# An experts' stage rebuilt: two-round routing, coefficients by broadcast DMA, weighting on GpSimd

## The chip, the cores and the metric

The kernel runs on one core of a Trainium2 chip. The metric is the device time of an execution in microseconds (us). Engines: TensorE (PE, with its weight loads PEld), VectorE (DVE), ScalarE (ACT), GpSimd (POOL) and SyncE (SP), which issues the DMA transfers here.

## The reference

Two residual layers over x (16 batches of 128 tokens, width 128), all in float32. The first is a mixture of experts with 8 experts of width 64, of which each token takes its best two, and a shared expert of width 128:

```python
logits = (x @ wt.T + repeat(g @ wg.T)) / 2
scores = softmax(logits); topk_w, topk_idx = top_k(scores, 2)
topk_w = topk_w / (topk_w.sum(-1) + 1e-20)
y = sum over the two chosen e of topk_w * ((leaky(x @ w_gate[e]) * (x @ w_up[e])) @ w_down[e])
y = y + (leaky(x @ sw_gate) * (x @ sw_up)) @ sw_down
x = x + y
```

The second is an attention layer (16 heads of 64, one shared key and value head, a null key and value, unit-length queries and keys, a bias by relative position from a small network of two hidden layers, causal mask), with a normalisation before and one behind: `x = x + ln(softmax(q k + bias) v @ Wout)`. The change leaves its code as it is, apart from two scale factors named below.

## The kernel before

All engines are programmed by hand: each has its list of instructions in order, and semaphores tie them. The 16 batches form four groups q of 512 tokens. The experts' 512 hidden columns and the shared expert's 128 make five chunks c of 128 columns; chunk 4 is the shared one.

**Front.** SyncE issues all loads in one queue: constants, the router, the tokens by group, then the weights `wg`, `wu`, `wd` whole, then those of the attention, all before anything is waited for. TensorE transposes the tokens of each group (line 306), ScalarE copies them to `xT`, and `logits` (line 294) makes a matmul of 8 columns per batch. VectorE computes the two layers of the position network (`layer`, lines 1061 to 1071), then the routing for all 16 batches at once (lines 1094 to 1121, arrays of 128 columns), splits the coefficients into three bf16 parts (to line 1125), which TensorE transposes by batch (line 381) and ScalarE copies to `cT`.

**Experts.** For each group and chunk TensorE makes `gate_up`: two matmuls of 512 columns (lines 336 and 339; in float32 each is two records), then `coefficients` (line 345), a matmul that spreads the two experts' coefficients over the 128 partitions, and `down` (line 357) of an earlier chunk, four matmuls of eight records that add up in `Y`, ahead of which line 355 fills `Y` with zeros at the start of a group. ScalarE scales the gate by 0.01 (line 726). VectorE takes the maximum with the gate (`leaky`, 1134), multiplies by the up part (`gated`, 1151) and by the coefficients (`weighted`, 1142). While group q runs, VectorE adds the residual of group q-1 and starts its normalisation, with GpSimd for the squares (1632) and the scaling (1638). GpSimd's other work there is the mask (1615) and two products for the null key and value.

**Attention.** TensorE waits for all experts' passes and for the bias table `biasr`, which goes through a DRAM scratch (lines 256 and 261), and starts with `normalised_T(0)` (line 568). `queries(0)` (line 482) waits for the residual of the last group, which VectorE does after `null_query_weights` (line 1416).

The order on TensorE after the first group:

```python
for q in range(1, NG):
    for c in range(MC):
        gate_up(q, c)
        if c < EC:
            coefficients(q, c)
        if c >= 2:
            down(q, c - 2)
        else:
            down(q - 1, c + 3)
```

Of the kernel before, what the change touches and what calls it, by code (L numbers as in the profile page):

```python
# [7 lines left out]
F32 = mybir.dt.float32  # L8
# [12 lines left out]
MC = EC + 1  # L21
GB = 4
# [16 lines left out]
C_FIRST, C_LAST = slice(0, C_FLIP), slice(C_FLIP, CONST)  # L39
# [3 lines left out]
def build(nc, a, out):  # L43
    ctx = ExitStack()
    with ctx:
# [6 lines left out]
        def sem(name):  # L52
# [7 lines left out]
        rank = const[:, C_RANK:C_RANK + B * E].rearrange("p (b e) -> p b e", e=E)  # L60
        pos = const[:, C_POS:C_POS + 1]
        identb = sb("identb", [128, 128], BF16)
        esel = sb("esel", [3 * E, EC, 128], BF16)
        eself = sb("eself", [3 * E, EC, 128])
        ones = sb("ones", [128, 128])
# [14 lines left out]
        wtT = sb("wtT", [128, E])  # L80
        wgT = sb("wgT", [D, E])
        condT = sb("condT", [D, B])
        gl = sb("gl", [B, B, E])
# [7 lines left out]
        frs = sb("frs", [128, D])  # L91
# [26 lines left out]
        cp = sb("cp", [128, B, 3, E], BF16)  # L118
        cT = sb("cT", [3 * E, B * T], BF16)

        gs = sb("gs", [128, MC, GT])
        hub = sb("hub", [128, 2, GT])
        hh = sb("hh", [128, MC, GT])

        q2 = sb("q2", [128, NH, D])
        kvs = sb("kvs", [128, 2, NH + 2 * D])
        fro = sb("fro", [128, 8])
# [34 lines left out]
        scratch = nc.dram_tensor("relbias_scratch", (NH, REL), F32, kind="Internal").ap()  # L162


        l_pos, l_route, l_moe, l_att, l_mask = (sem(n) for n in (
            "l_pos", "l_route", "l_moe", "l_att", "l_mask"))
        l_rows, l_late = sem("l_rows"), sem("l_late")
        l_x = [sem(f"l_x{g}") for g in range(NG)]
        d_rel, d_bias, d_out = sem("d_rel"), sem("d_bias"), sem("d_out")

        one = {n: sem(n) for n in (
            "p_wt", "p_gl", "p_xT", "p_lg", "p_cT", "p_h1T", "p_h1", "p_h2T", "p_rel", "p_relT", "p_nvw",
            "p_bias", "p_xnT", "a_e1", "a_r1", "a_exp", "a_nk", "a_bias", "a_xT", "a_cT", "a_xnT", "a_hT",
            "a_relT", "a_wo", "g_nvblk", "g_nk", "v_fror", "v_nkrow", "v_wt", "v_gld", "v_d", "v_cp", "v_hs",
            "v_hg", "v_hT", "v_relT", "v_nk", "v_nvw", "v_wkvn", "v_lnp", "v_ones", "v_fro", "p_fro",
            "a_fro", "g_mask", "v_onesb")}
        v_set = sem("v_set")

        m_gate, m_up, m_cb, m_d, m_lk, m_hu, m_h, m_x1, m_st, m_sq, m_vr, m_sd, m_nt, m_xn = (sem(n) for n in (
            "m_gate", "m_up", "m_cb", "m_d", "m_lk", "m_hu", "m_h", "m_x1", "m_st", "m_sq", "m_vr", "m_sd", "m_nt",  # L180
            "m_xn"))
# [38 lines left out]
        def _(sp):  # L220
            def load(dst, src, s):
                sp.dma_start(dst, src).then_inc(s, 16)

            load(const[:, C_FIRST], a["c_const"][:, C_FIRST], l_route)
            load(router[:], a["p_router"], l_route)
            load(cond[:], a["cond_64"], l_route)
            for g in range(NG):
                load(xa[:, g * GB:(g + 1) * GB, :], a["x"][g * GB:(g + 1) * GB].rearrange("b t h -> t b h"), l_x[g])
                if g == 1:
                    early = slice(0, 3 * H)  # L230
                    load(rows[:, early], a["p_rows"][:, early].to_broadcast([128, 3 * H]), l_rows)
# [3 lines left out]
            for dst, ex, sh in ((wg, "L0_cond_w_gate", "L0_cond_sw_gate"), (wu, "L0_cond_w_up", "L0_cond_sw_up")):  # L235
                load(dst[:, 0:EC, :].rearrange("p c (e m) -> p (c e) m", m=M), a[ex].rearrange("e h m -> h e m"), l_moe)
                load(dst[:, EC, :], a[sh], l_moe)
            load(eself[:], a["c_esel"], l_moe)
            load(w2[:], a["L1_cond_w2"], l_late)
            load(const[:, C_LAST], a["c_const"][:, C_LAST], l_late)  # L240
            load(wd[:, 0:EC, :], a["L0_cond_w_down"].rearrange("(c e) m h -> (e m) c h", e=2), l_moe)
            load(wd[:, EC, :], a["L0_cond_sw_down"], l_moe)
# [9 lines left out]
            for r in range(2):  # L252
                load(masku[D * r:D * r + 1], a["mask"].rearrange("(o b) t -> o b t", o=1), l_mask)
# [16 lines left out]
        L_ROUTE, L_POS, L_LATE, L_MOE, L_ATT = 16 * 3, 16 * 2, 16 * 2, 16 * 7, 16 * 10  # L270

        GATE, UP = (bk[1], bk[2], bk[1], bk[2], bk[0]), (bk[3], bk[4], bk[3], bk[4], bq[:, 1, :])
        CB, Y = bk[5], bq[:, 0, :]

        def filled(q, c):


            return c + 2 if q == 0 and c in (2, 3) else MC * q + c + 1

        @block.tensor
        def _(pe):
# [7 lines left out]
            def logits(g):  # L291
                pe.wait_ge(one["a_xT"], g + 1)
                for b in range(g * GB, (g + 1) * GB):
                    last = mm(bk[5][:, b * E:(b + 1) * E], xT[:, b * T:(b + 1) * T], wtT[:], start=False,
                              stop=(b == B - 1), skip_group_check=True)
                if g == NG - 1:
                    last.then_inc(one["p_lg"], 1)


            pe.wait_ge(one["v_wt"], 3)  # L300
            mm(bk[0][0:B, 64:64 + E], condT[:], wgT[:], start=True, stop=True).then_inc(one["p_gl"], 1)

            for g in range(NG):
                pe.wait_ge(l_x[g], 16)
                for i in range(GB):
                    last = tr(bk[1 + g][:, i * T:(i + 1) * T], xa[:, g * GB + i, :], ident)
                last.then_inc(one["p_xT"], 1)
                if g == 0:
                    pe.wait_ge(one["v_gld"], 1)
                    pe.wait_ge(one["v_ones"], 1)  # L310
                    mm(bk[5][:, 0:B * E], ones[0:B, :], gl[:].rearrange("p b e -> p (b e)"), start=True, stop=False,
                       skip_group_check=True)
                else:
                    if g == 3:

                        pe.wait_ge(one["v_hT"], 1)
                        pe.wait_ge(l_pos, L_POS)
                        mm(bk[0][:, 0:H], phT[:], w1[:], start=True, stop=True).then_inc(one["p_h1"], 1)
                    logits(g - 1)
                if g == 2:  # L320
                    pe.wait_ge(one["v_hs"], 1)
                    tr(bk[0][:, 0:H], ph[:, 0, :], ident).then_inc(one["p_h1T"], 1)
            logits(NG - 1)


            def gate_up(q, c):

                x_q = xT[:, q * GT:(q + 1) * GT]
                first = q == 0
                if c in (2, 3):  # L330
                    read = MC * q + c - 1
                elif not first:
                    read = MC * q if c == EC else MC * q - 2 + c
                if c in (2, 3) or not first:
                    pe.wait_ge(m_lk, read)
                mm(GATE[c][:], wg[:, c, :], x_q, start=True, stop=True).then_inc(m_gate, 1)  # L336
                if c in (2, 3) or not first:
                    pe.wait_ge(m_hu, read)
                mm(UP[c][:], wu[:, c, :], x_q, start=True, stop=True).then_inc(m_up, 1)  # L339

            def coefficients(q, c):

                if c > 0 or q > 0:
                    pe.wait_ge(m_h, EC * q + c)
                mm(CB[:], esel[:, c, :], cT[:, q * GT:(q + 1) * GT], start=True, stop=True).then_inc(m_cb, 1)

# [1485 lines left out]
```

## Time and profile before

| | us |
|---|---|
| median of 3 runs (range) | 339.98 (339.98 to 341.94) |
| profiled execution | 339.65 |
| its span, first to last instruction | 337.9 |
| busy in the span: TensorE / VectorE / ScalarE / GpSimd | 300.1 / 267.6 / 216.4 / 123.4 |
| first down projection (line 357) | 34.81 |
| first transpose of normalised tokens (line 568) | 88.20 |

The span is read in stages: the loads and the routing up to the first down projection, the experts up to line 568, then the attention. Start times are counted from the span's start. A busy TensorE is not TensorE at its peak, since its matmuls are pipelined.

### The profile page before, as it was taken

The page shows a single profiled execution, that of the slowest core. Times are in us where ns is not written, and L with a number is a line of the kernel's source. Part 1 is how long each engine was busy: PE and PEld are TensorE (multiplying, and loading weights), DVE is VectorE, ACT ScalarE, POOL GpSimd, SP SyncE. Part 2 cuts the span into 40 slices and gives each one's busy share as a digit, 9 for nine tenths or more (in the row PEclk, how much of TensorE's full clock was granted, in tenths as well). Part 3 has the DMA queues.
Part 4 walks back from the last instruction along what each step waited for, and adds up shares of the span by engine and source line. Part 5 has one row for each costly group of instructions (what it writes and reads, how often), then busy time and mean ns, then how long its engine had stood idle before and what let it go on. Part 6 is the DMA issues. An engine that isn't in the chain of part 4 may idle for free.

```text
span 337.9 us, 7450 instructions
## 1 busy us (share of the span) xinstructions
PE 300.1 (89%) x2013; PEld 199.2 (59%) x2013; DVE 267.6 (79%) x1174; ACT 216.4 (64%) x845; POOL 123.4 (37%) x255
## 2 busy tenths in 40 slices
PE   4896999999995979889999999999999999999762
PEld 4842555455663657557576675675756757667532
DVE  2698788879867696779989889898898998989730
ACT  2333222221469395878878988889897887888841
POOL 0040302011202224263553544636445355345652
PEclk9999999999998789999999999999999999999997
DMA  6923000000000000000000000000000000000000
GB/s 176 239 65 102 27 0 0 2 0 2 2 0 0 3 0 3 1 17 2 10 2 11 9 2 9 3 9 11 2 10 8 4 8 3 9 3 8 4 9 16
DMA packets 12545, 6.64 MB, mean 20 GB/s; under 512 B 3494, under 2 KB 12222, under 8 KB 12504
## 3 DMA queue, kind: packets, MB, share of 16 engines
q1 hardware_dynamic: 12504, 6.17, 6.9%
q8 instruction: 16, 0.26, 0.3%
q14 instruction: 25, 0.20, 0.2%
HBM read 5.10 MB, written 1.06 MB: 18 GB/s over the span
## 4 chain that ended last, share of the span: by engine, by line
PE 53%; ACT 18%; DVE 15%; issue 8%; POOL 2%; DMA 2%; SPq 1%; POOLq 0%; ACTq 0%; DVEq 0%
ACT pr L770 11%; PE bk L530 10%; PE bk L452 6%; PE bk L438 6%; PE bq L357 5%; PE bq L501 5%; PE bk L336 4%; DVE nm L1262 3%; PE bk L339 3%; ACT q L800 3%; ACT oT L817 3%; PE bk L470 2%; DVE ssb L1251 2%; PE bq L482 2%; PE bk L531 2%
## 5 line engine op out<-in xcount | busy, mean ns | idle before, releaser
L770 ACT ACTIVATE pr<-ssb,nm 128x128 f32<-128x128 f32 x256 | 98.9, 388 | 7.7 <-DVE nm L1262 7.7
L1670 POOL TENSOR_TENSOR pr<-pr,rden 128x512 f32<-128x512 f32 x64 | 66.6, 1041 | 66.1 <-DVE rden L1280 66.1
L1251 DVE CUSTOM_DVE_ANT_0 ssb<-bk,bias 128x128 f32<-128x128 f32 x256 | 58.5, 285 | 11.8 <-PE bk L438 11.8
L1288 DVE COPY pT<-bk 128x512 f32<-128x512 f32 x64 | 43.7, 683 | 7.7 <-PE bk L452 7.3
L770 ACT ACTIVATION_READ_ACCUMULATOR pr<-ssb,nm 128x1 f32 x256 | 48.1, 188 | 0.0
L452 PE MATMUL bk<-const,pr 128*128 128x128 f32 x256 | 41.2, 285 | 5.7 <-POOL pr L1670 3.9
L452 PEld LDWEIGHTS bk<-const,pr 128*128 128x128 f32 x256 | 28.3, 143 | 23.1 <-POOL pr L1670 15.1
L470 PE MATMUL bk<-pT,kvs 128*64 128x256 f32 x256 | 35.6, 399 | 2.8 <-issue 1.8
L438 PE MATMUL bk<-kT,qT 64*128 64x128 f32 x512 | 37.2, 285 | 0.0
L726 ACT ACTIVATE gs<-bk 128x512 f32<-128x512 f32 x20 | 11.9, 594 | 38.0 <-PE bk L336 38.0
L530 PE MATMUL bk<-wo,oT 128*128 128x128 f32 x256 | 33.9, 288 | 2.3 <-ACT anT L826 1.1
L438 PEld LDWEIGHTS bk<-kT,qT 64*128 64x128 f32 x512 | 31.1, 187 | 7.2 <-issue 7.2
L530 PEld LDWEIGHTS bk<-wo,oT 128*128 128x128 f32 x256 | 31.2, 199 | 5.5 <-issue 5.5
L482 PE MATMUL bq<-wq,xT 128*128 128x512 f32 x64 | 31.0, 601 | 0.0
L862 ACT ACTIVATE qT<-bq 128x512 f32<-128x512 f32 x32 | 18.9, 590 | 12.4 <-PE bq L501 12.4
L1649 POOL TENSOR_TENSOR pnd<-nm,nnl 128x8 f32<-128x8 f32 x32 | 6.5, 204 | 46.5 <-issue 27.1
L470 PEld LDWEIGHTS bk<-pT,kvs 128*64 128x64 f32 x256 | 16.2, 138 | 11.8 <-issue 4.4
L1295 DVE TENSOR_REDUCE ss<-q 128x8 f32<-128x512 f32 x32 | 21.8, 681 | 1.4 <-ACT q L800 1.3
L357 PEld LDWEIGHTS bq<-wd,hh 128*128 128x128 f32 x160 | 19.4, 191 | 5.3 <-issue 5.3
L357 PE MATMUL bq<-wd,hh 128*128 128x128 f32 x160 | 22.1, 284 | 0.0
L800 ACT ACTIVATE q<-bq 128x512 f32<-128x512 f32 x32 | 18.6, 581 | 4.7 <-PE bq L482 4.7
L1271 DVE TENSOR_TENSOR den<-rsum,pn 128x4 f32<-128x4 f32 x64 | 13.1, 205 | 10.2 <-ACT pn L782 8.7
(205 smaller groups left out, 528.7 us busy)
## 6 DMA issues: line engine op xcount, KB each, us to landing
xa<-in_x SPq DMA_DIRECT2D x4, 256.0 KB, 4.4
biasr<-relbias_scratch SPq DMA_DIRECT2D x4, 256.0 KB, 4.0
out<-ores SPq DMA_DIRECT2D x16, 64.0 KB, 1.6
wq<-in_L_cond_Wq SPq DMA_DIRECT2D x1, 512.0 KB, 4.0
wo<-in_L_cond_Wout SPq DMA_DIRECT2D x1, 512.0 KB, 5.0
rows<-in_p_rows SPq DMA_DIRECT2D x1, 304.0 KB, 5.9
wg<-in_L_cond_w_gate SPq DMA_DIRECT2D x1, 256.0 KB
wu<-in_L_cond_w_up SPq DMA_DIRECT2D x1, 256.0 KB
```

What stands on the lines that cost most here:

```text
L357: last = mm(Y[:, i * H:(i + 1) * H], hh[:, c, i * T:(i + 1) * T], wd[:, c, :], start=False, stop=(c == MC - 1), skip_group_check=True)
L438: last = mm(SB[r][:, i * T:(i + 1) * T], qT[rows_r, m % 2, HG * half + i, :], kT[rows_r, m % 2, :], start=False, stop=True, skip_group_che ...
L452: last = tr(PTB[:, i * T:(i + 1) * T], pr[:, g, i, :], ident)
L470: last = mm(XB[D * r:D * r + D, w:w + 256], kvs[:, m % 2, NH + D:], pT[:, 2 * half + r, w:w + 256], start=True, stop=True)
L482: mm(bq[:, half, :], xT[:, m * T:(m + 1) * T], wq[:, half * 512:(half + 1) * 512], start=True, stop=True).then_inc(t_q[half], 1)
L530: mm(PB[:, 0:H], oT[:, m % 2, c, :], wo[:, c, :], start=(c == 0), stop=False)
L770: last = fn(pr[:, g, i, :], ssb[:, g, i, :], ACT.Exp, scale=-1.0, bias=nm[:, m % 2, h:h + 1], accum_out=rsum[:, m % 2, h:h + 1])
L800: fn(q2[:, 8 * half:8 * half + 8].rearrange("p h d -> p (h d)"), bq[:, half, :], ACT.Square).then_inc(c_q2[half], 1)
L1251: last = v.tensor_tensor_reduce(ssb[:, g, i, :], SB[g % 2][:, i * T:(i + 1) * T], bias[:, h, :], 1.0, 3e38, ALU.add, ALU.min, mx[:, h:h + 1])
L1288: v.tensor_copy(pT[:, g, :], PTB[:]).then_inc(c_pT[g], 1)
L1295: v.tensor_reduce(ss[:, 8 * half:8 * half + 8], q2[:, 8 * half:8 * half + 8], AX.X, ALU.add).then_inc(e_sq[half], 1)
L1670: g_.tensor_tensor(pr[:, g], pr[:, g], by_head, ALU.mult).then_inc(e_pn[g], 1)
```

## The change

The experts' stage is written anew; the attention's order of work stays.

- **Loads.** The tokens and the gate and up weights come by group and by chunk, in turn. Behind `wd` SyncE waits for the coefficients of round 0, stores them to a DRAM scratch, waits for the store and issues eight loads of 64 partitions, each of which reads an expert's rows once per partition; only then come the other weights. Round 1 holds groups 1 to 3 and is stored in the same way later.
- **Routing in two rounds.** The router is the stationary operand (`wtT`, 32 columns), the tokens stream by: one matmul per group, a transpose back, the same steps on VectorE (arrays of 32 and of 96 columns), cut in three parts with `gated` between. `logits_T(1)` stands behind `down(0)` on TensorE.
- **Experts.** No coefficient matmul. ScalarE applies Prelu with slope 0.01, VectorE makes `gated` into one of ten slots, GpSimd multiplies the slot by the coefficients in SBUF. `Y` is double.
- **Others.** The position network moves between the chunks, its second layer behind `gated(10)`, its table's store behind chunk 14. The scale `fro` of the value weights and of `Wout` goes. `variance(2)` and `deviation(2)` stand behind the last `gated`.

The diff, cut to its core:

```diff
@@ SyncE: loads @@
+            load_tokens(0)
+            load_gate_up(0)
+            load_gate_up(1)
...
+            load_gate_up(4)
+            load(const[:, C_MID], a["c_const"][:, C_MID], l_rows)
...
+            load(wd[:, EC, :], a["L0_cond_sw_down"], l_down)
+            def store_coefficients(r):
+                lo, hi = (0, GB * E) if r == 0 else (GB * E, B * E)
+                sp.wait_ge(one["a_cT"], r + 1)
+                sp.dma_start(coefs[lo:hi], cT[0:hi - lo, r, :]).then_inc(d_cf, 16)
+                sp.wait_ge(d_cf, 16 * (r + 1))
+            def load_coefficients(q):
+                first, per_i = (0, E) if q == 0 else (GB * E + (q - 1) * E, (NG - 1) * E)
+                for c in range(EC):
+                    if q >= 2:
+                        sp.wait_ge(m_h, EC * (q - 2) + c + 1)
+                    for e in range(2):
+                        src = bass.AP(tensor=coefs.tensor, offset=(first + 2 * c + e) * T,
+                                      ap=[[0, M], [per_i * T, GB], [1, T]])
+                        sp.dma_start(cb[M * e:M * e + M, q % 2, c, :].rearrange("p (i t) -> p i t", t=T),
+                                     src).then_inc(l_cb[q], 16)
+            store_coefficients(0)
+            load_coefficients(0)
             load(w1[:], a["L1_cond_w1"], l_pos)
...
+            store_coefficients(1)
+            for q in range(1, NG):
+                load_coefficients(q)
@@ TensorE @@
+            def logits(r):
...
+                    last = mm(LT[32 * k:32 * k + 32, :], wtT[:], xT[:, g * GT:(g + 1) * GT], start=True, stop=True)
+            def gate_up(n):
...
+                if n >= 2:
+                    pe.wait_ge(m_gs, n - 1)
+                mm(GATE[n % 2][:], wg[:, c, :], x_q, start=True, stop=True).then_inc(m_gate, 1)
+                if n >= 2:
+                    pe.wait_ge(m_hu, n - 1)
+                mm(UP[n % 2][:], wu[:, c, :], x_q, start=True, stop=True).then_inc(m_up, 1)
+            tokens_T(0)
...
+            logits(0)
+            gate_up(0)
+            logits_T(0)
+            gate_up(1)
+            tokens_T(1)
+            gate_up(2)
+            coefficients_T(0)
+            tokens_T(2)
+            gate_up(3)
+            tokens_T(3)
+            gate_up(4)
+            logits(1)
+            gate_up(5)
+            down(0)
+            logits_T(1)
+            gate_up(6)
+            down(1)
...
+            down(3)
+            coefficients_T(1)
+            gate_up(9)
+            down(4)
+            hidden_T(1)
+            gate_up(10)
+            down(5)
...
+            for n in range(15, CHUNKS):
+                gate_up(n)
+                down(n - 2)
+            down(CHUNKS - 2)
+            down(CHUNKS - 1)
@@ ScalarE @@
+                fn(gs[:, n % 2, :], GATE[n % 2][:], ACT.Prelu, alpha=SLOPE).then_inc(m_gs, 1)
@@ VectorE @@
+            def gated(n):
+                dve.wait_ge(m_up, n + 1)
+                dve.wait_ge(m_gs, n + 1)
+                if n >= SLOTS:
+                    dve.wait_ge(m_d, n - SLOTS + 1)
+                v.tensor_tensor(hh[:, n % SLOTS, :], gs[:, n % 2, :], UP[n % 2][:], ALU.mult).then_inc(m_hu, 1)
+            logits_T(0)
+            route(0, 0)
+            gated(0)
+            route(0, 1)
+            route(0, 2)
+            gated(1)
...
+            layer(1, g0)
+            gated(2)
+            layer_gate(1)
+            gated(3)
+            gated(4)
+            logits_T(1)
+            gated(5)
+            route(1, 0)
+            gated(6)
+            route(1, 1)
+            gated(7)
+            route(1, 2)
+            gated(8)
...
+            gated(10)
...
+            layer(2, g1)
+            layer_gate(2)
+            gated(11)
...
+            gated(19)
+            variance(2)
+            deviation(2)
@@ GpSimd @@
+            def weighted(n):
+                q, c = divmod(n, MC)
+                pool.wait_ge(m_hu, n + 1)
+                pool.wait_ge(l_cb[q], 32 * EC)
+                g_.tensor_tensor(hh[:, n % SLOTS, :], hh[:, n % SLOTS, :], cb[:, q % 2, c, :], ALU.mult).then_inc(m_h, 1)
```

## Rows read from the trace of the kernel before

**Rows 1.** Windows: length, busy us of each engine (instructions), granted clock, DMA.

```profile
36.00:88.10 52.10, 51.56 (x232) 29.00 (x231) 42.81 (x78) 12.67 (x27) 8.58 (x8) 1.00 0.00 1
```

**Rows 2.** Timeline of TensorE: start, duration, line, form, records.

```profile
53.15 1.02 PE L336 MATMUL bk<-xT,wg 128*128 128x512 f32 x2
54.01 1.02 PE L339 MATMUL bq<-xT,wu 128*128 128x512 f32 x2
54.87 1.05 PE L357 MATMUL bq<-wd,hh 128*128 128x128 f32 x8
55.76 1.02 PE L336 MATMUL bk<-xT,wg 128*128 128x512 f32 x2
...
58.88 1.02 PE L336 MATMUL bk<-xT,wg 128*128 128x512 f32 x2
...
62.01 1.02 PE L336 MATMUL bk<-xT,wg 128*128 128x512 f32 x2
```

**Rows 3.** Groups by line, VectorE and GpSimd, experts' stage: busy us, mean ns.

```profile
L1142 DVE TENSOR_TENSOR hh<-hub,bk 128x512 f32<-128x512 f32 x14 | 9.6, 687 | 0.5
...
L1632 POOL TENSOR_TENSOR sq<-xc 128x512 f32<-128x512 f32 x3 | 3.1, 1041 | 29.4 <-DVE xc L1172 29.4
```

**Rows 4.** Timeline of the front, TensorE and VectorE.

```profile
4.91 1.12 PE L306 MATMUL bk<-const,xa 128*128 128x128 f32 x4 [0.62 <-DMA xa<-in_x]
...
17.79 2.05 PE L336 MATMUL bk<-xT,wg 128*128 128x512 f32 x2
...
19.38 0.28 DVE L1094 TENSOR_REDUCE rs<-bk 128x16 f32<-128x128 f32 x1
...
26.96 0.17 DVE L1117 SCALAR_TENSOR_TENSOR rs<-rs 128x16 f32<-128x16 f32 x1
...
27.45 0.29 DVE L1121 TENSOR_TENSOR rt<-rt,rs 128x128 f32<-128x128 f32 x1
...
34.81 1.16 PE L357 MATMUL bq<-wd,hh 128*128 128x128 f32 x8
```

**Rows 5.** Timeline of VectorE: first layer of the position network.

```profile
8.15 0.35 DVE L1057 SCALAR_TENSOR_TENSOR ph<-rows,const 128x128 f32<-128x128 f32 x1 [3.29 <-DMA rows<-in_p_rows]
...
10.71 0.29 DVE L1067 TENSOR_TENSOR ph<-ph,rows 128x128 f32<-128x128 f32 x1
...
12.62 0.29 DVE L1071 TENSOR_TENSOR ph<-ph 128x128 f32<-128x128 f32 x1
```

**Rows 6.** DMA: SyncE's timeline, landing of `biasr`, and one load's size and landing.

```profile
27.82 0.32 SPq L256 DMA_DIRECT2D relbias_scratch<-relT  x1
29.25 2.04 SPq L261 DMA_DIRECT2D biasr<-relbias_scratch  x4
...
DMA to landing us min/median/max: 3.4/4.0/4.4
...
rows<-in_p_rows SPq DMA_DIRECT2D x1, 304.0 KB, 5.9
```

**Rows 7.** Windows early in the attention, columns as in Rows 1.

```profile
104.00:106.00 2.00, 0.57 (x4) 0.33 (x4) 2.00 (x16) 2.00 (x10) 0.32 (x1) 1.00 0.00 0
...
108.00:110.00 2.00, 1.09 (x4) 0.72 (x4) 1.03 (x4) 1.75 (x10) 0.26 (x2) 0.50 0.00 0
...
114.00:116.00 2.00, 2.00 (x20) 1.60 (x20) 0.84 (x3) 1.18 (x3) 0.00 (x0) 0.83 0.04 8
```

**Rows 8.** Timeline where the experts end and the attention begins.

```profile
87.34 1.21 DVE L1416 TENSOR_REDUCE wkvn<-q 128x16 f32<-128x1024 f32 x1
...
88.20 0.60 PE L568 MATMUL bk<-const,xc 128*128 128x128 f32 x4
...
89.58 1.98 PE L482 MATMUL bq<-wq,xT 128*128 128x512 f32 x4
```

**Rows 9.** Timeline in the attention, GpSimd and VectorE.

```profile
217.29 1.04 POOL L1670 TENSOR_TENSOR pr<-pr,rden 128x512 f32<-128x512 f32 x1
217.37 0.98 DVE L1262 TENSOR_TENSOR nm<-mx,nnl 128x4 f32<-128x4 f32 x1
```

More of the change, by code:

```diff
@@ L21 @@
 MC = EC + 1
+SLOTS = 2 * MC
 GB = 4
@@ L320, in _ @@
[L320 to L326, printed above, removed]
-                x_q = xT[:, q * GT:(q + 1) * GT]
[L329 to L345, printed above, removed]
-            def down(q, c):
+            def logits(r):
+                if r == 0:
+                    pe.wait_ge(one["v_gl"], 1)
+                else:
+                    pe.wait_ge(one["a_cT"], 1)
+                for k, g in enumerate(ROUND[r]):
+                    pe.wait_ge(one["a_xT"], g + 1)
+                    last = mm(LT[32 * k:32 * k + 32, :], wtT[:], xT[:, g * GT:(g + 1) * GT], start=True, stop=True)
+                last.then_inc(one["p_lg"], 1)
@@ new lines, in logits_T, with coefficients_T @@
+            def logits_T(r):
+                pe.wait_ge(one["v_lgT"], r + 1)
+                if r > 0:
+                    pe.wait_ge(one["v_cf"], r)
+                wide = 32 * len(ROUND[r])
+                for i in range(GB):
+                    last = tr(LG[:, i * wide:(i + 1) * wide], lgT[0:wide, i * T:(i + 1) * T], ident[0:wide, 0:wide])
+                last.then_inc(one["p_lgT"], 1)
+            def coefficients_T(r):
+                pe.wait_ge(one["v_cf"], r + 1)
+                batches = GB * len(ROUND[r])
+                tr(LT[0:batches * E, 0:T], rt[:, 7, 0:batches, :].rearrange("p b e -> p (b e)"),
+                   ident).then_inc(one["p_cT"], 1)
@@ L1217, in _ @@
-            leaky(0, 4)
-            gated(0, 4)
-            dve.wait_ge(one["a_fro"], 3)
-            v.reciprocal(fro[:, 5:6], fro[:, 4:5]).then_inc(one["v_fror"], 1)
-            for q in range(1, NG):
-                for c in range(MC):
-                    leaky(q, c)
-                    gated(q, c)
-                    if c < EC:
-                        weighted(q, c)
-                    if c == 1:
-                        residual(q - 1)
-                        token_sums(q - 1)
-                    if c == 2:
-                        centre(q - 1)
-                    if c == 3:
-                        variance(q - 1)
-                    if c == 4:
-                        deviation(q - 1)
+            gated(10)
@@ new lines, in _ @@
+            dve.wait_ge(one["p_h1"], 1)
+            link(v.tensor_tensor(h, LT[:, 0:H], b1, ALU.add))
+            layer(2, g1)
+            layer_gate(2)
+            gated(11)
+            residual(0)
+            token_sums(0)
+            gated(12)
+            centre(0)
+            gated(13)
+            variance(0)
+            dve.wait_ge(one["p_rel"], 1)
+            v.scalar_tensor_tensor(out=rel[:], in0=LG[:, 0:NH], scalar=-1.0, in1=b2, op0=ALU.mult,
+                                   op1=ALU.subtract).then_inc(one["v_relT"], 1)
@@ new lines, in _ @@
+            gated(14)
+            deviation(0)
+            residual(1)
+            token_sums(1)
+            gated(15)
+            centre(1)
+            gated(16)
+            variance(1)
+            dve.wait_ge(l_att, L_ATT)
+            v.tensor_scalar(ksc8[:], ksc[:], qsc[:, 0:1], -SCALE, ALU.mult, ALU.mult).then_inc(one["v_ksc"], 1)
+            gated(17)
+            deviation(1)
+            residual(2)
+            token_sums(2)
+            gated(18)
+            centre(2)
+            gated(19)
```

518 lines of the change are left out of this document (248 added, 270 removed).

## The prediction

> **What bounds the kernel now.** I read the windows by stage first, because the change touches only what lies ahead of the attention. The experts' stage runs from the first down projection to the first transpose of the normalised tokens, and in its steady part TensorE is busy 51.56 of 52.10 us [rows 1], so there each matmul taken away is time gained. Then I read TensorE's timeline over three chunks: a chunk without a coefficient matmul takes 55.76 - 53.15 = 2.61 us from gate to gate, one with it 62.01 - 58.88 = 3.13 us [rows 2]. The reader is to see that nothing but the matmuls fills a chunk: a gate or up pair starts 0.86 us after the one before it, the eight records of a down projection take 0.89 us, and L345 costs 0.52 us with the turn it brings. VectorE has three passes of 0.69 us a chunk and is not the limit [rows 3]. The front is another case: there TensorE waits for the routing, and the first down projection starts at 34.81 us although the tokens are there at 4.91 us [rows 4].
>
> The sum is made against the profiled execution, 339.65 us with a span of 337.9 us; the median shown, 339.98 us, lies 0.33 us higher. The point that I forecast is the start of `normalised_T(0)`, 88.20 us now [rows 8]; what follows is the same code.
>
> **Part by part: the work of TensorE.** The 16 coefficient matmuls, the split of the coefficients with its 16 bf16 transposes and the column sum for `fro` go. The 32 logits matmuls become four pairs of 512 columns. After the change a chunk is gate, up, down: 2.61 us. ScalarE takes over the leaky function (Prelu, taken at the price of the copy it replaces; line 680 stays the only table load in the code), VectorE loses two of three passes, GpSimd gains 16 of 1.04 us against VectorE's 0.69 us [rows 3]. Per group of 13.3 us GpSimd then has 4 weightings, squares and a normalisation, 6.2 us, so it does not become the bound. What its extra 0.35 us costs is latency, and only at the two places below where TensorE waits for it. The Trainium skill, page "GPSIMD Engine Reference", section "Performance versus the Vector engine", has the engine at half of VectorE's rate in such work; by that a weighting would be an estimated 1.37 us and the end 0.7 us later than mine. The row gives 1.5 times, and I go by the row.
>
> **Part by part: the front.** The first wide pair took 2.05 us at 17.79 us [rows 4] against 1.02 us in the chunks later [rows 2], so I price the first pairs of the run at twice 0.86 us, 1.7 us each. Tokens at 4.9, transposes to 6.0, copy, logits of group 0 from 6.9 to 8.6, first gate and up to 12.0, `logits_T(0)` to 12.5. The routing of before took 27.74 - 19.38 = 8.4 us to the coefficients, with two instructions held by GpSimd in it. An instruction of 128 elements takes 0.29 us, one of 16 elements 0.17 us [rows 4]. For 32 elements I take 0.19 us and 0.03 us to the next: 19 steps at 0.22 us and one `gated`, 4.9 us, to 17.4. From there two arms run.
>
> The first arm is the coefficients' way through DRAM. Transpose and copy 0.6 us (18.0). SyncE stores and waits: on the like store of the bias table it was 29.25 - 27.82 = 1.43 us from issue to the next issue [rows 6] (19.4). Then eight loads of 128 KB. No row has them; the nearest is `biasr`, also 1 MB in pieces of 512 B from DRAM: four issues in 2.04 us, landing 3.4 to 4.4 us after issue. Eight issues at 0.51 us put the last start at 3.6 us. Below: 5.4 us in all, if the size counts and not the issues (3 issues of `biasr` and 4.0 us less a little). Above: 3.6 us + 5.9 us = 9.5 us, with the slowest landing of a broadcast in the rows. I take 6.5 us, nearer `biasr`, since half the size lands sooner (25.9). Weighting 1.04 us: the first down projection can start at 27.0.
>
> The second arm is VectorE's order: `gated(1)` (18.1), layer 1 up to its normalisation 2.85 us (8.15 to 11.00) [rows 5] (21.0), `gated(2)` (21.7), which the up half of chunk 4 waits for; that pair (22.6), three logits pairs 2.6 us (25.2), chunk 5 (26.9). Both arms meet: **first down projection at 27.0**, against 34.81. SyncE's other loads (w1, wq, wo and so on) queue behind its wait for the coefficients; their users come after 33 us, and some 16 issues of about 0.5 us are done by then.
>
> **Part by part: the second wait.** `logits_T(1)` stands behind `down(0)` in TensorE's order, so round two of the routing starts only at 28.4. VectorE needs 19 steps at 0.285 us (96 elements, between the same two rows), two `gated` and some time held by GpSimd: an instruction with two SBUF operands that usually takes 0.15 us took 0.98 us beside a GpSimd pass [rows 9]. With 0.7 us for that it is 7.5 us (35.9). TensorE, with three chunks of gate, up, down in the same time, reaches `coefficients_T(1)` at 36.2. Transpose and copy (36.8), store (38.2), loads (44.7), weighting (45.8). TensorE has meanwhile only chunk 9, `down(4)`, a transpose and chunk 10 and stands at `down(5)` from 41.1. **A wait of 4.7 us is exposed here**, in place of the 0.52 us that was in each chunk. Queued behind it are the second layer of the bias table (VectorE) and all later chunks. Bounds: 3.6 us to 7.7 us by the loads' bounds.
>
> During such a wait the clock is at stake. After TensorE was busy 0.57 us of 2 in 104:106, the granted clock stood at 0.50 (1.2 GHz) in 108:110 and was back at 1.00 for part of 114:116 (mean 0.83), after the matmuls had set in again [rows 7]. Cost: nothing, if it holds, to about 3.7 us, half of the whole low stretch. I charge 2.0 us. The Trainium skill, page "TensorE: Matmul & The Clock Gate", section "The HAM clock gate", has an idle engine fall to 1.2 GHz and sustained work lift it again; by that rule the charge stays and a version without it is the less likely one. The trace agrees with its 0.50 after the idle time.
>
> From 45.8: nine gate and up at 1.72 us (15.5), fifteen down projections at 0.89 us (13.4), two zero fills 0.6 us, four small matmuls of the bias table 1.3 us: 30.8 us, and 2.0 us for the clock: 78.6. Layer 2 takes 12.91 - 8.15 = 4.8 us [rows 5], to which GpSimd may add 2 to 3 us; TensorE has 6.4 us of chunks 11 and 12 over it. The bias table is now stored some 14 us ahead of the end and needs 1.43 us + 6 us; covered by chunks 15 to 19. Groups 2 and 3 of the coefficients have been asked for long before.
>
> At the end `variance(2)` and `deviation(2)` now stand behind `gated(19)` instead of between chunks, ahead of `null_query_weights` (1.21 us) and the last residual, which `queries(0)` waits for [rows 8]: with two 0.2 us instructions on ScalarE about 2.2 us, of which 1.0 us is not covered. So the front ends as if at 79.6 instead of 88.2, a gain of 8.6 us: **339.65 - 8.6 = 331.0 us**.
>
> **Rivals.** *No wait is exposed* (0.2): the loads land fast, or chunks run slower beside them, and the clock holds. Up to 4.7 + 2.0 us less: 324.3 to 328 us. For it speaks that `biasr` moved 1 MB in about 6 us with only four issues; against it, the order of TensorE leaves just 4.9 us of work between the second coefficients and `down(5)`. *The waits are longer* (0.2): loads at 9.5 us each time (two times 3.0 us) and VectorE held by GpSimd for 1 to 2 us more in routing and layer 2: 337 to 339 us. For it: the 0.98 us row. Against: in this stage most VectorE passes read PSUM. *Slower than before* (0.08): the broadcast. Each load reads the same 512 B for 64 partitions; the one broadcast whose rate can be read, 304 KB landed in 5.9 us [rows 6], would make 20 us of 1 MB. Two exposed loads, 13.5 us more each: 358 us. It decides from 12.7 us a load on (331.0 + 2 x 6.2 us reaches 343). Against it: that load was issued among all the others of the start.
>
> **How the numbers follow.** The forecast has 0.52 with its own range of 328 to 335 us (loads between their bounds, clock 0 to 3.7 us). For 8 in 10 I go from 326 to 339 us, into both neighbours. A measurement of this kernel tells about 1% from no change. Faster by over 1% (below 336.2): the forecast, the first rival and a little of the second, 0.76. Within 1%: most of the second, 0.14. Slower: the broadcast and what of the longer waits goes beyond, 0.10.
>
> **What would show it.** Right: gate to gate 2.6 us in the last chunks; first `down` at 26 to 28 us; TensorE idle 3 to 7 us ahead of `down(5)`, waiting for GpSimd's weighting, that for a DMA; granted clock below 1 behind it; `normalised_T(0)` near 79 us. Wrong: loads of the coefficients that take over 10 us; a wait at the later groups' first `down`; VectorE instructions of the routing at 1 us each; a different length of the attention behind it.

## The result, and the profile after

The changed kernel takes 338.73 us (median of 20 runs, 337.38 to 341.02) where before takes 341.12 us (339.94 to 343.15): a ratio of 0.9938, 95% interval 0.9918 to 0.9958. It is faster by 0.6%, some 2 us, where I had forecast 8.6 us. The profiled execution took 339.69 us with a span of 337.9 us, 0.96 us above the median, so it shows the stage's times and not the gain.

The timeline of the changed kernel, 17 to 54 us and 84 to 92 us, shows the chain that counts; lines that are no part of it are left out. Columns: start, duration, engine, line, form, records, and in brackets the idle time before it and what ended it. Line numbers are those of the changed kernel: L361 is `coefficients_T`, L254 the store of the coefficients, L266 their loads, L385 the zero fill ahead of `down(0)`, L1674 GpSimd's weighting, L391 `down`, L355 `logits_T`, L615 `normalised_T`, L530 `queries`.

```profile
18.01 0.29 PE L361 MATMUL bk<-const,rt 128*32 128x128 f32 x1 [0.55 <-DVE rt L1171]
18.62 0.33 SPq L254 DMA_DIRECT2D coef_scratch<-cT  x1
20.03 5.30 SPq L266 DMA_DIRECT2D cb<-coef_scratch  x8
25.92 0.39 PE L385 MATMUL bq<-zrow 1*128 1x512 bf16 x1
28.27 4.93 POOL L1674 TENSOR_TENSOR hh<-hh,cb 128x512 f32<-128x512 f32 x4 [18.14 <-DMA cb<-coef_scratch]
29.59 1.37 PE L391 MATMUL bq<-wd,hh 128*128 128x128 f32 x8 [3.28 <-POOL hh L1674]
30.75 0.85 PE L355 MATMUL bk<-const,lgT 96*128 96x96 f32 x4
...
40.45 0.27 PE L361 MATMUL bk<-const,rt 128*96 128x128 f32 x1
41.06 0.33 SPq L254 DMA_DIRECT2D coef_scratch<-cT  x1
42.60 11.82 SPq L266 DMA_DIRECT2D cb<-coef_scratch  x18
50.75 3.71 POOL L1674 TENSOR_TENSOR hh<-hh,cb 128x512 f32<-128x512 f32 x3 [17.55 <-DMA cb<-coef_scratch]
52.07 2.08 PE L391 MATMUL bq<-wd,hh 128*128 128x128 f32 x8 [6.59 <-POOL hh L1674]
...
85.86 0.60 PE L615 MATMUL bk<-const,xc 128*128 128x128 f32 x4
...
88.68 1.96 PE L530 MATMUL bq<-wq,xT 128*128 128x512 f32 x4 [1.36 <-DVE xa L1187]
```

The front did get shorter: the first `down` starts at 29.59 us, against 34.81 [rows 4]. But TensorE stood still for 3.28 us ahead of it, and for 6.59 us ahead of `down(5)`. Both times GpSimd's weighting released it, and that had waited for the loads. 2.34 us were left at `normalised_T(0)` (85.86 against 88.20 [rows 8]), 0.9 us at `queries(0)`.

The windows of the changed kernel, columns as in [rows 1], show what came on top:

```profile
30.00:32.00 2.00, 2.00 (x12) 1.78 (x11) 0.33 (x2) 0.00 (x0) 2.00 (x3) 0.60 0.97 343
32.00:34.00 2.00, 2.00 (x4) 0.76 (x3) 1.79 (x5) 0.61 (x2) 1.20 (x1) 0.55 1.00 240
...
48.00:50.00 2.00, 0.00 (x0) 0.00 (x0) 0.00 (x0) 0.00 (x0) 0.00 (x0) 0.50 0.72 201
...
52.00:54.00 2.00, 1.93 (x9) 1.94 (x10) 0.00 (x0) 0.00 (x0) 2.00 (x3) 0.50 0.88 205
54.00:56.00 2.00, 2.00 (x5) 1.04 (x5) 0.92 (x4) 0.30 (x2) 1.68 (x2) 0.50 0.75 192
56.00:58.00 2.00, 2.00 (x6) 0.93 (x5) 1.76 (x4) 0.10 (x1) 1.19 (x1) 0.58 0.71 205
...
60.00:84.00 24.00, 24.00 (x125) 15.88 (x124) 18.77 (x35) 5.83 (x14) 16.07 (x14) 1.00 0.20 54
```

In 48:50 TensorE does nothing and the granted clock is 0.50. Behind each wait it is busy nearly all the time at a granted clock of 0.50 to 0.60, until 34 us and until 58 us, and its matmuls take about twice as long: the `down` at 52.07 us takes 2.08 us, where the same one takes 1.16 us in the run without the wait. From 60 us on it works as forecast: full, at 1.00.

Three more views of the changed kernel: two gate matmuls in a row (pitch 2.61 us), the group of the weighting on the page (busy, mean ns), and the answer for the buffer of the coefficients (issue in ns, landing in us).

```profile
73.12 1.02 PE L373 MATMUL bk<-xT,wg 128*128 128x512 f32 x2
75.73 1.02 PE L373 MATMUL bk<-xT,wg 128*128 128x512 f32 x2
```

```profile
L1674 POOL TENSOR_TENSOR hh<-hh,cb 128x512 f32<-128x512 f32 x16 | 19.9, 1265 | 41.9 <-DMA cb<-coef_scratch 36.8
```

```profile
L266 SPq DMA_DIRECT2D cb<-coef_scratch x32: 607/617/684, 20.0 to 57.8; - x32
...
DMA to landing us min/median/max: 3.2/3.6/4.2
```

Eight issues take 5.30 us and the last lands some 3.6 us behind its issue; the weighting starts 8.24 and 8.15 us behind the first issue.

### The profile page after: what moved, and what is told of

Its sections match the earlier page's. It is cut to its first block, busy times and chain, and to the rows that moved or that the text cites. A ratio compares the mean times of both kernels' runs of the same rounds, so it can differ in the third digit from the quotient of the medians.

```text
span 337.9 us, 7389 instructions
## 1 busy us (share of the span) xinstructions
PE 293.0 (87%) x1963; PEld 193.3 (57%) x1963; DVE 248.6 (74%) x1155; ACT 212.8 (63%) x839; POOL 143.0 (42%) x271
## 4 chain that ended last, share of the span: by engine, by line
PE 53%; ACT 17%; DVE 13%; issue 7%; DMA 4%; SPq 3%; POOL 2%; POOLq 0%; ACTq 0%; DVEq 0%
ACT pr L824 11%; PE bk L578 10%; PE bk L500 6%; PE bk L486 6%; PE bq L549 5%; PE bq L391 4%; PE bk L373 4%; PE bk L376 3%; DVE nm L1314 3%; PE bk L518 3%; ACT q L854 3%; ACT oT L871 3%; SPq L266 3%; DVE ssb L1303 3%; PE bq L530 2%
## 5 line engine op out<-in xcount | busy, mean ns | idle before, releaser
L1674 POOL TENSOR_TENSOR hh<-hh,cb 128x512 f32<-128x512 f32 x16 | 19.9, 1265 | 41.9 <-DMA cb<-coef_scratch 36.8
L530 PE MATMUL bq<-wq,xT 128*128 128x512 f32 x64 | 30.9, 600 | 1.4 <-DVE xa L1187 1.4
L391 PEld LDWEIGHTS bq<-wd,hh 128*128 128x128 f32 x160 | 21.1, 200 | 17.4 <-POOL hh L1674 10.5
L391 PE MATMUL bq<-wd,hh 128*128 128x128 f32 x160 | 22.0, 287 | 9.9 <-POOL hh L1674 9.9
L373 PE MATMUL bk<-xT,wg 128*128 128x512 f32 x40 | 23.7, 679 | 0.0
L518 PEld LDWEIGHTS bk<-pT,kvs 128*64 128x64 f32 x256 | 16.2, 138 | 11.6 <-issue 4.0
L376 PE MATMUL bk<-xT,wu 128*128 128x512 f32 x40 | 22.6, 648 | 0.2 <-DVE hh L1178 0.2
```

Of the source, the lines that this page charges most:

```text
L373: mm(GATE[n % 2][:], wg[:, c, :], x_q, start=True, stop=True).then_inc(m_gate, 1)
L376: mm(UP[n % 2][:], wu[:, c, :], x_q, start=True, stop=True).then_inc(m_up, 1)
L391: last = mm(Y[q % 2][:, i * H:(i + 1) * H], hh[:, n % SLOTS, i * T:(i + 1) * T], wd[:, c, :], start=False, stop=(c == MC - 1), skip_group_ ...
L518: last = mm(XB[D * r:D * r + D, w:w + 256], kvs[:, m % 2, NH + D:], pT[:, 2 * half + r, w:w + 256], start=True, stop=True)
L530: mm(bq[:, half, :], xT[:, m * T:(m + 1) * T], wq[:, half * 512:(half + 1) * 512], start=True, stop=True).then_inc(t_q[half], 1)
```

## The experiments

My theory: the two waits for a group's loads, and the lower clock behind them, ate the gain. Rivals: GpSimd's slower weighting bounds the stage; or the attention gives the gain back. The transpose of the first coefficients (L361) starts anywhere from 16.6 to 18.2 us in the profiled executions shown here, so I count stage times from there: in the changed kernel `normalised_T(0)` comes 85.86 - 18.01 = 67.85 us behind it.

**No wait for the loads.**

```diff
-pool.wait_ge(l_cb[q], 32 * EC)
-g_.tensor_tensor(hh[..], hh[..], cb[:, q % 2, c, :], ALU.mult)
+g_.tensor_tensor(hh[..], hh[..], cbx[:], ALU.mult)   # cbx: 128x512 of ones
```

> The weighting on GpSimd multiplies by a constant buffer of ones, so that it does not wait for the broadcast; stores and loads still run as traffic, and the coefficients are not applied. Theory 1 (the two waits for the coefficients, 3.28 and 6.59 us, and the lower clock behind them ate the gain): first down projection at about 26.3 us instead of 29.59, no wait ahead of down(5), normalised_T(0) at 73 to 75 us instead of 85.86, and a time of 326 to 329 us, 0.960 of before. Rival A (GpSimd's weighting at 1.27 us, with VectorE held beside it, bounds the stage): the waits for GpSimd stay in another form, normalised_T(0) not before 82 us, 335 us or more. Rival B (the attention gives back what the experts' stage gains): normalised_T(0) at 73 to 75 us, but 335 us or more all the same.

Measured: 325.50 us, ratio 0.9505 (0.9472 to 0.9538). TensorE's timeline:

```profile
18.23 0.28 PE L366 MATMUL bk<-const,rt 128*32 128x128 f32 x1 [1.47 <-DVE rt L1176]
...
26.46 1.16 PE L396 MATMUL bq<-wd,hh 128*128 128x128 f32 x8
...
41.26 1.16 PE L396 MATMUL bq<-wd,hh 128*128 128x128 f32 x8
...
72.31 0.60 PE L620 MATMUL bk<-const,xc 128*128 128x128 f32 x4
```

SyncE here also waits for a buffer's earlier loads before it fills it again. Neither `down` waits, and `normalised_T(0)` is 54.08 us behind the first coefficients, 13.8 us sooner than in the changed kernel. GpSimd still does all 16 weightings, so its rate is not what held the changed kernel. From `queries(0)` (75.13 us) to the end of the span it is 248.6 us, in before 248.3 us and in the changed kernel 249.2 us: the attention gives nothing of the gain back. Both rivals fall.

**A semaphore for each chunk.**

```diff
-l_cb = [sem(..) for q in range(NG)]
+l_cb = [[sem(..) for c in range(EC)] for q in range(2)]
-pool.wait_ge(l_cb[q], 32 * EC)
+pool.wait_ge(l_cb[q % 2][c], 32 * (q // 2 + 1))
```

> Each chunk's weighting waits for its own two loads, on a semaphore of its own, not for all eight of its group. Theory 1: the first two loads are issued by 21.3 and landed at 24.5 us, before TensorE is ready at 26.3, so the wait of 3.28 us is gone; round two follows 3.3 us sooner; ahead of down(5) the first pair of loads has landed 3.9 us after the first issue instead of 8.15 us, so about 2.5 us of the 6.59 us stay; with part of the clock back normalised_T(0) at 76.5 to 78.5 us and 329 to 331.5 us, 0.970 of before. If the loads of a group land together, whatever the order of their issue (the broadcast is limited by what moves, not by its issues): both waits stay within 1 us and the time is 337 to 339 us. Rival A: weighted earlier, but 335 us or more.

Measured: 327.41 us, 0.9572 (0.9535 to 0.9609), below the 329 to 331.5 us expected. Four semaphores elsewhere are shared to make room; the order of work stays. Its timeline:

```profile
16.63 0.28 PE L361 MATMUL bk<-const,rt 128*32 128x128 f32 x1 [0.56 <-DVE rt L1171]
...
24.85 1.16 PE L391 MATMUL bq<-wd,hh 128*128 128x128 f32 x8
25.85 0.49 PE L355 MATMUL bk<-const,lgT 96*128 96x96 f32 x4
...
34.03 0.27 PE L361 MATMUL bk<-const,rt 128*96 128x128 f32 x1
...
41.69 2.07 PE L391 MATMUL bq<-wd,hh 128*128 128x128 f32 x8 [2.63 <-POOL hh L1674]
...
74.12 0.60 PE L615 MATMUL bk<-const,xc 128*128 128x128 f32 x4
```

The first wait is gone, 2.63 of the 6.59 us are left, and `normalised_T(0)` stands at 57.49 us: 10.4 of the 13.8 us come from letting each weighting wait for its own 256 KB only.

**TensorE kept busy in the waits.**

```diff
+pe.wait_ge(one["v_lgT"], 2); filler(5)   # ahead of down(0)
+pe.wait_ge(one["v_hT"], 1); filler(9)    # ahead of down(5)
```

> TensorE gets matmuls without use (384 columns into a PSUM buffer that nobody reads at that point): five ahead of down(0), nine ahead of down(5), so that it does not stand while it waits. The waits stay: down(0) at about 29.6, down(5) at about 51 to 52 us. If the lower clock behind each wait is a cost of its own (30:34 at 0.55 to 0.60 and 48:58 at 0.50 to 0.58 in the profile after), the granted clock is 1.00 behind both and the time falls by 2.5 to 4 us: 335 to 336.5 us, 0.985 of before. If the low clock runs beside work that is bound by other engines anyway, the time stays within 1 us of the changed kernel: 338 to 339.5 us.

Measured: 333.76 us, 0.9750 (0.9707 to 0.9793), below the expected range. The waits are there (`down(0)` 29.39, `down(5)` 50.52 us); the windows behind them:

```profile
30.00:32.00 2.00, 2.00 (x12) 1.32 (x12) 0.98 (x5) 0.19 (x1) 2.00 (x3) 1.00 0.99 347
...
52.00:54.00 2.00, 2.00 (x9) 1.10 (x8) 1.39 (x5) 0.41 (x2) 2.00 (x2) 1.00 0.72 210
```

With the clock at 1.00, the way from `logits_T(1)` to the second coefficients takes 8.19 us instead of 9.70, and from `down(5)` to `normalised_T(0)` 31.44 instead of 33.79 us. So the low clock alone cost 1.5 + 2.35 = 3.9 us. With the two waits this closes the account of the run without the wait: 3.28 + 6.59 + 3.9 = 13.8 us. The ratios lie further apart (0.9938 to 0.9750, 6.4 us). The profiled execution, 335.30 us, is the slowest of the four; the two faster ones had a mean granted clock of 0.986, the other two 0.979, so the clock in the attention may have a part in the rest. No trace shows it, and the rest stays open.

**`logits_T(1)` ahead of `down(0)`** on TensorE, two lines exchanged.

> logits_T(1) stands ahead of down(0) in TensorE's order. Theory 1: round two of the routing starts at about 27 us instead of 30.75; VectorE meanwhile has layer work only, so the second coefficients, their store and loads come 3.5 us sooner, the first wait stays 3.3 us, the second falls from 6.59 to about 3 us: 334 to 336 us, 0.982 of before. If VectorE's routing, and not its start, sets the second coefficients (it is held by GpSimd, or by other passes in its order), they come at 39.5 us or later and the time is 337.5 to 339 us.

Measured: 338.52 us, 0.9894 (0.9855 to 0.9934): the theory's 3.5 us did not come. VectorE's and TensorE's timelines:

```profile
26.60 0.26 DVE L1156 TENSOR_TENSOR rt<-rt,rs 128x96 f32<-128x96 f32 x1
...
33.98 0.69 DVE L1178 TENSOR_TENSOR hh<-gs,bk 128x512 f32<-128x512 f32 x1 [7.12 <-PE bk L376]
34.58 0.25 DVE L1158 SCALAR_TENSOR_TENSOR rt<-rt,bk 128x96 f32<-128x96 f32 x1
...
40.03 0.27 PE L361 MATMUL bk<-const,rt 128*96 128x128 f32 x1
```

Part 0 of the second routing is done at 26.9 us, but in VectorE's order `gated(6)` (L1178) comes next. It waits 7.12 us for chunk 6, which TensorE makes only behind `down(0)` and its wait. So the first wait delays the second coefficients through the order of VectorE, whatever the start of the routing.

**What a group's loads cost.** Three runs: longer pieces, half the bytes, fewer loads.

```diff
-src: ap=[[0, M], [per_i * T, GB], [1, T]]       # 64 x 4 pieces of 512 B, eight loads
+src: ap=[[0, M], [1, GT]]                        # long pieces: 64 of 2 KB, eight loads
+src: ap=[[0, M], [per_i * T, GB // 2], [1, T]]   # half the bytes, eight loads
+src: ap=[[0, M], [2 * GT, EC], [1, GT]]          # two loads of 512 KB
```

For the first and the third, the last step of the routing also writes the coefficients in the order [expert, batch, token].

> The coefficients lie in DRAM as [expert, batch, token], so that a load reads one run of 2 KB per partition instead of four of 512 B; eight loads of 128 KB on one semaphore as in the changed kernel. If the number of pieces sets the price: an issue falls from 0.66 us towards 0.2 to 0.4 us, the eight loads have landed about 6 us after the first issue instead of 8.15, both waits shrink by about 2 us and lead to less low clock: 333 to 336 us, 0.980 of before. If the bytes set it: issues and landing stay (8.15 us), the waits stay at 3.3 and 6.6 us, and the time is 337.5 to 339.5 us, 0.994.

> Each of the eight loads brings the coefficients of two batches of four only, 64 KB instead of 128 KB, in half as many pieces; the other half of the buffer is ones, so half the tokens stay unweighted. If bytes or pieces set the price of a load: landed 5 to 6 us after the first issue, both waits about 2.5 us shorter, 332 to 336 us. If a load has a fixed price (its issue 0.66 us and a delay of about 3 us): landed after 8 us, 337.5 to 339.5 us. Together with the run on long pieces it tells bytes from pieces: pieces, if both are quick; bytes, if this one alone is.

> The coefficients lie as [expert, batch, token], and a group's eight loads of 128 KB become two of 512 KB each, still on one semaphore. The runs with long pieces and with half the bytes left the issue at 0.62 to 0.65 us and shortened only the landing, 3.6 to 2.9 and 2.7 us. If the number of issues is what makes a group's loads long: 1 MB is there 4.5 to 5.5 us after the first issue instead of 8.15, both waits shrink by about 3 us, the first to nothing, the second to 3 to 4 us, and the time is 329 to 332 us, 0.967 of before. If 1 MB takes its time however it is asked for: 7 us or more, 335 to 337 us, as with the long pieces alone (0.986).

| run | issue to issue | median landing | first issue to weighting, both groups | ratio (95%) |
|---|---|---|---|---|
| changed kernel | 0.66 us | 3.6 us | 8.24, 8.15 us | 0.9938 (0.9918 to 0.9958) |
| pieces of 2 KB | 0.62 us | 2.9 us | 7.72, 7.52 us | 0.9862 (0.9817 to 0.9908) |
| half the bytes | 0.65 us | 2.7 us | 7.48, 7.55 us | 0.9829 (0.9791 to 0.9868) |
| two loads | 0.66 us | 6.9 us | 8.53, 7.84 us | 0.9923 (0.9893 to 0.9952) |

Issue to issue is the stretch of the first group's issues by their number: 5.30, 4.99 and 5.22 us by 8, 1.32 us by 2. All expectations of a much quicker group failed: the first two times (336.85 and 336.26 us) lie between their two expected ranges, the third (338.66 us) above both. With eight loads their issues are a floor that neither bytes nor pieces move: 8 x about 0.65 us, and a landing behind the last. With two loads the landing grows in their place. The windows of that run:

```profile
24.00:28.00 4.00, 1.22 (x4) 0.16 (x2) 0.75 (x2) 0.60 (x1) 0.51 (x1) 1.00 1.07 230
...
48.00:52.00 4.00, 0.00 (x0) 0.00 (x0) 0.00 (x0) 0.00 (x0) 0.97 (x1) 0.59 1.06 216
```

The DMA engines are full (1.07 and 1.06), with other weights or the next group behind. So two limits lie at the same 7.5 to 8.5 us. What was done to one of them alone won at most 0.8 us a group and 1.1% of the time (0.9829 against 0.9938, with half the tokens unweighted); waiting for less won 3.7% (0.9572).

**The tail.** `null_query_weights` ahead of `variance(2)`, the residual ahead of `deviation(2)`; on the changed kernel, and with the semaphores.

> At the end of the stage null_query_weights stands ahead of variance(2) and the last residual ahead of deviation(2) in VectorE's order. My prediction charged 1.0 us for this tail; the profile after shows TensorE idle for 1.36 us ahead of queries(0), released by the residual. If that wait is the tail's price: queries(0) 1.2 to 1.4 us earlier and 337.3 to 337.7 us in the median, 0.990 of before. If the normalisation of group 2, now later, is waited for in the attention instead: no gain, 0.994.

> The semaphores per chunk (0.957 of before) and the changed tail (1.36 us of TensorE's wait ahead of queries(0) removed), nothing else. If the two gains add: 0.953 of before, queries(0) 59.0 us behind the transpose of the first coefficients, 325.5 to 326.5 us where before is at 342. If the tail's gain is taken up by the attention: 0.957.

Measured: 0.9871 (0.9838 to 0.9903) and 0.9572 (0.9534 to 0.9611). In both traces `queries(0)` follows `normalised_T(0)` after 1.48 us instead of 2.82, so 1.34 us are won there; `queries(0)` is 59.0 us behind the first coefficients with the semaphores, as expected. The ratios can't settle a gain of this size: the first lies 0.0067 below the changed kernel's, the second where the semaphores alone stood (0.9572), and each interval reaches 0.003 to 0.004 to either side.

**Semaphores and a denser routing.**

```diff
-down(0); logits_T(1)
+logits_T(1); down(0)
-route(1, 0); gated(6); route(1, 1); gated(7); route(1, 2); gated(8)
+route(1, 0); route(1, 1); gated(6); route(1, 2); gated(7); gated(8)
-gate_up(8); down(3); coefficients_T(1)
+coefficients_T(1); gate_up(8); down(3)
```

> A semaphore for each chunk's loads, and round two of the routing without chunks between its parts: logits_T(1) ahead of down(0), parts 0 and 1 ahead of gated(6), part 2 ahead of gated(7), coefficients_T(1) behind down(2). With the semaphores alone 2.63 us of idle time were left ahead of down(5), and the run with logits_T(1) moved alone showed VectorE waiting 7.12 us in gated(6), between two parts of the routing: its place in VectorE's order, not its start, set the second coefficients. Theory: coefT(1) at 31.4 to 32 us instead of 34.0, down(5) without a wait, the granted clock 1.00 from 25 us to the end of the stage, normalised_T(0) at 70 to 71.5 us instead of 74.1, 323 to 325 us, 0.945 of before. If GpSimd's weighting (1.27 us, and VectorE held beside it) is what bounds chunks 5 to 8 by then: the wait turns into short ones in each chunk and the time stays at 326 to 328 us.

Measured: 327.14 us, 0.9573 (0.9540 to 0.9607): in the ratio no better than the semaphores alone. The wait ahead of `down(5)` is gone and the clock stays at 1.00, but the second coefficients are only 1.0 us sooner behind the first (16.41 against 17.40 us), and TensorE now waits for them. The stage is 1.5 us shorter all the same: `normalised_T(0)` (73.67 us) is 55.99 us behind the first coefficients against 57.49. The profiled execution loses about that behind it: from `queries(0)` (76.50 us) to the end it is 249.6 us, against 248.4 us with the semaphores alone. Its timeline, GpSimd, VectorE and TensorE:

```profile
25.54 2.56 POOL L1674 TENSOR_TENSOR hh<-hh,cb 128x512 f32<-128x512 f32 x2 [0.31 <-DMA cb<-coef_scratch]
...
26.88 0.26 DVE L1153 TENSOR_TENSOR rt<-bk,rs 128x96 f32<-128x96 f32 x1
27.06 1.16 DVE L1154 TENSOR_TENSOR rt<-rt,const 128x96 f32<-128x96 f32 x1
...
28.52 1.27 POOL L1674 TENSOR_TENSOR hh<-hh,cb 128x512 f32<-128x512 f32 x1 [0.42 <-DMA cb<-coef_scratch]
28.54 1.37 DVE L1156 TENSOR_TENSOR rt<-rt,rs 128x96 f32<-128x96 f32 x1
...
34.09 0.32 PE L361 MATMUL bk<-const,rt 128*96 128x128 f32 x1 [1.47 <-DVE rt L1171]
```

Two-operand steps of this size take 0.26 us with no weighting beside them (L1160 and L1161 in this trace). L1154 and L1156 run beside one and take 1.16 and 1.37 us, to just behind its end (28.10 and 29.79 us). L1153, with one operand in PSUM, is not held.

**All together, with one load per chunk.** The source is `[[GT, 2], [0, M], [1, GT]]`, two experts in one load of 256 KB.

> A combination: one load of 256 KB and one semaphore per chunk, coefficients as [expert, batch, token], logits_T(1) ahead of down(0), parts 0 and 1 of the second routing ahead of gated(6) and part 2 ahead of gated(7), coefficients_T(1) between gate_up(8) and down(3), and the tail of the run on the tail. In the run with the dense routing the second coefficients came 16.4 us behind the first ones (17.1 with the semaphores alone), but their transpose stood one chunk too early, and TensorE waited 1.47 us there. Theory: transpose at 33 us if the first is at 16.6, the second weighting 1 us sooner by the single issue, a wait ahead of down(5) of 0 to 1 us, the granted clock at 1.00 to the end of the stage, queries(0) at about 72 us, 322 to 324.5 us, 0.945 of before. If GpSimd's passes, which hold VectorE for 1.2 us at a time, take it back: 325 to 327 us, no better than the semaphores alone (0.957).

Measured: 375.47 us, 1.1005 (1.0966 to 1.1045). Two windows of it, the second from the wait ahead of the second group:

```profile
24.00:26.00 2.00, 2.00 (x10) 0.99 (x8) 1.12 (x3) 0.60 (x1) 0.00 (x0) 1.00 0.13 51
52.00:54.00 2.00, 0.00 (x0) 0.00 (x0) 0.26 (x1) 0.00 (x0) 0.00 (x0) 1.00 0.12 46
```

While such loads are all that moves, the DMA share is 0.12 to 0.13, two engines of 16, at about 50 KB/us. From 58 us on a weighting starts about every 5.3 us, and the stage goes at that pace. An issue of these loads took SyncE 5.1 us at the median, not 0.6. This run says nothing on the rest of the combination. (The expectation puts the second coefficients 17.1 us behind the first with the semaphores alone; their trace has 17.40 us.)

**All together, with two loads per chunk.**

> The combination again, with two loads of 128 KB per chunk in place of the single one, whose landing took 5.3 us per chunk at 0.12 to 0.13 of the DMA engines' time: a semaphore per chunk, the long pieces, logits_T(1) ahead of down(0), the denser second routing with coefficients_T(1) between gate_up(8) and down(3), and the changed tail. Theory: a wait ahead of down(5) of 0 to 1 us, the granted clock at 1.00 to the end of the stage, queries(0) 56.0 to 56.8 us behind the transpose of the first coefficients (60.3 with the semaphores alone), 322 to 324.5 us where before is at 342, 0.945. If GpSimd's passes, which hold VectorE for 1.2 us at a time, take it back: no better than the semaphores and the tail together (below).

Measured: 323.78 us, 0.9484 (0.9451 to 0.9517): the best version, 4.6% below the changed kernel (0.9484 / 0.9938). Its timeline and one window:

```profile
16.79 0.28 PE L361 MATMUL bk<-const,rt 128*32 128x128 f32 x1 [0.57 <-DVE rt L1172]
...
40.19 1.16 PE L391 MATMUL bq<-wd,hh 128*128 128x128 f32 x8 [1.00 <-POOL hh L1677]
...
73.38 1.99 PE L530 MATMUL bq<-wq,xT 128*128 128x512 f32 x4
```

```profile
48.00:72.00 24.00, 23.86 (x124) 15.99 (x125) 20.30 (x36) 5.43 (x13) 16.86 (x14) 1.00 0.28 82
```

`queries(0)` is 56.59 us behind the first coefficients, inside the expected 56.0 to 56.8. The code differs from the run before in the coefficient loads alone, so the one load per chunk is what cost 1.1005 against 0.9484. Against the semaphores with the tail (59.0) the stage won 2.4 us: the second coefficients come 16.47 us behind the first instead of 17.41, and the wait ahead of `down(5)` is 1.00 us instead of 2.67, with the clock at 1.00 behind it. What the long pieces and the order of the routing each gave of that isn't separated.

## Why the prediction was wrong

The direction was right and the size was not: 331.0 us forecast, 338.73 measured. The time is that of the second rival, "The waits are longer", 337 to 339 us, to which I gave 0.2, and so is its direction, but not its sum. It had the loads 6.0 us longer over both places and VectorE held for 1 to 2 us more. Measured, the loads were 3.4 us longer and the clock cost 1.9 us more; with the clock at 1.00 the way from `logits_T(1)` to the second coefficients took 8.19 us against 7.8 forecast, which leaves at most 0.4 us for VectorE. Before itself took 341.12 us beside it, 1.1 us more than the median I started from. That the number falls into the rival's 2 us is in part luck. The steps, in us:

| from, to | forecast | measured | miss |
|---|---|---|---|
| start, first coefficients | 17.4 | 18.0 | +0.6 |
| to `down(0)` | 9.6 | 11.6 | +2.0 |
| to `logits_T(1)` | 1.4 | 1.2 | -0.2 |
| to `coefficients_T(1)` | 7.8 | 9.7 | +1.9 |
| to `down(5)` | 9.6 | 11.6 | +2.0 |
| to `normalised_T(0)` | 32.8 | 33.8 | +1.0 |
| tail to `queries(0)` | 2.4 | 2.8 | +0.4 |

The sum is +7.7 us at `queries(0)`, in an execution 0.96 us above the median.

- **The step that failed: "I take 6.5 us" for eight loads.** They took 8.24 and 8.15 us, +3.4 us in two exposed places. The bounds, 5.4 to 9.5 us, held; the choice between them did not. I took 0.51 us an issue from `biasr` [rows 6] and let half the size land sooner; the eight started 0.66 us apart, which makes 1.05 us of the miss at each place, and the last took 3.6 us from its issue to the weighting's start, where 2.9 us were left. At the first place I had put the wait at nothing, since both arms were to meet at 27.0 us. TensorE was through with its other work 8.3 us behind the first coefficients (25.92 + 0.39 us), where I had 9.5, so it stood for 3.28 us.
- **The range counted the slow loads once.** It gave 328 to 335 us for loads between their bounds and a clock of 0 to 3.7 us. The loads stand in the sum twice, and with these upper bounds at both places it comes to 331.0 + 2 x 3.0 + 1.7 = 338.7 us.
- **The clock charge was too small, and it was placed once.** 2.0 us were charged behind `down(5)`; there it measured 2.35 us, and another 1.5 us in the second routing behind the first wait, which I had taken to be free of a wait. Together 3.9 us, a little above my bound of 3.7 us.
- **A weighting is 1.265 us, not 1.04.** The rows had one tensor read twice [rows 3]. The Trainium skill, page "GPSIMD Engine Reference", section "Performance versus the Vector engine", has GpSimd at about half of VectorE's rate, by which I had estimated 1.37 us; 1.265 / 0.687 = 1.84 lies nearer to that than to the row's 1.5. The longer weighting cost 0.2 us at each wait and was not the bound, as forecast.
- **TensorE's work was right.** Without waits and clock the forecast has 78.6 - 17.4 - 4.7 - 2.0 = 54.5 us from the first coefficients to `normalised_T(0)`; the run without the wait shows 54.08. The pitch of 2.61 us and the table's store under cover came out too, and the attention from `queries(0)` on kept its length to 0.9 us (249.2 against 248.3 us).
- **The slow broadcast did not happen** in the form that the change uses (landing 3.6 us). Another form of load ran at about 50 KB/us, near the 52 KB/us of that rival; nothing here shows a common cause, so I take that for chance.
- **The tail** cost 2.82 - 1.38 = 1.44 us [rows 8] against 1.0, and the runs on it won 1.34 us of that back by order alone.

## What to carry to other kernels

When a buffer arrives in several loads, ask how much of it the first user needs: one semaphore over eight loads made the first weighting wait for the last landing, and with one semaphore per chunk the same change is worth 4.3% instead of 0.6% (0.9572 against 0.9938). Where a chain of small transfers is exposed, sum it at every place where it is exposed, in the range too, and add at each place what TensorE's lower clock costs behind the wait (3.9 us over two places here). A step moved earlier on one engine was worth nothing here while another engine's list had a waiting instruction between its parts.

## What the runs showed of the hardware

- An issue of a coefficient load costs SyncE 0.62 to 0.66 us with its gap, whether it moves 64 KB in 128 pieces, 128 KB in 64 or in 256 pieces, or 512 KB. The load on two DMA engines (next) took it 5.1 us at the median.
- A load whose source is two experts outermost kept the DMA share at 0.12 to 0.13, two of the 16 DMA engines, and made the kernel 10% slower. The Trainium skill, page "DMA: Bandwidth & Descriptors", section "Why a DMA increments its semaphore by 16 and not by 1", says that a transfer gets the largest number of engines up to 16 that divides the outermost dimension of size over one on both of its sides; with two experts outermost in the source that is two, and the trace agrees with its share.
- A VectorE instruction with two SBUF operands was held beside a weighting until GpSimd's pass ended: 0.26 us became 1.16 and 1.37 us. The Trainium skill, page "SBUF — State Buffer", section "SBUF: two separate sides", calls this pair of ports an exclusive lock for the whole instruction; the trace agrees.
